# A routed mixture-of-experts model on one core: transposition in its own PSUM bank, shared outputs moved, bulk one-hots, weights in two transfers

## The edit

Turned chunk c goes to PSUM bank 4 + (c - 1) % 4, the bank of the output four blocks back, and the wait follows it. The one-hot matrices are made by a few broadcast operations in place of one per column group; the sign of the second table is multiplied in on ScalarE, and the second table is built at block 2 in place of block 7. The shared outputs are computed ahead of the first turn, while the first gather runs, copied to SBUF by ScalarE, and their bias is folded into the experts' second biases. Blocks 8 to 13 leave into a second buffer, without waits for scatters. Each block's weights come in two transfers of 256 KB, and the loads of blocks 4 to 7 wait until the first gather has landed. ScalarE issues half of the read-back.

```diff
@@ -34,7 +34,8 @@
...
 PEEL = 2
-TABLE_AT = 7
+TABLE_AT = 2
+PARTS = 3
 RING = 4
@@ -309,6 +311,7 @@
...
         ring = ring + [last_slot]
+        ysb2, = carve(R4[:, NG * D:], [[U, D]])
         xg, = carve(R4[:, 2 * NI * D:], [[NCH, D]])
@@ -400,9 +403,13 @@
...
                 e = sp.value_load(bexp[0:1, at], min_val=0, max_val=E1 - 1)
-                sp.dma_start(ring[j], a["experts_w"][bass.ds(e, 1)].rearrange("o p f -> (o p) f")).then_inc(s[f"w_in{j}"], 16)
+                both = a["experts_w"][bass.ds(e, 1)].rearrange("o p f -> (o p) f")
+                for half in (slice(0, F1), slice(F1, F1 + 4 * D)):
+                    sp.dma_start(ring[j][:, half], both[:, half]).then_inc(s[f"w_in{j}"], 16)
             for j in range(U):
+                if j == U // 2:
+                    sp.wait_ge(s["g_in0"], 16)
                 load(j, slice(j, j + 1))
@@ -425,10 +432,9 @@
...
             for c, (lo, hi) in enumerate(TAIL):
-                for k in range(2):
-                    for g, end, r in even(lo, hi):
-                        src = yrow_dram[k * N + 128 * g:k * N + 128 * (end - 1) + r].rearrange("(g p) d -> p g d", p=r)
-                        sp.dma_start(yl[0:r, k * NG + g:k * NG + end, :], src).then_inc(s[f"yl_in{c}"], 16)
+                for g, end, r in even(lo, hi):
+                    src = yrow_dram[128 * g:128 * (end - 1) + r].rearrange("(g p) d -> p g d", p=r)
+                    sp.dma_start(yl[0:r, g:end, :], src).then_inc(s[f"yl_in{c}"], 16)
             result = out.rearrange("b t d -> (b t) d")
@@ -734,22 +740,23 @@
...
                 r = rows(j % NG)
-                pe.wait_ge(s["tabs_in"], j + 1)
+                if j % (NJ // PARTS) == 0:
+                    pe.wait_ge(s["tabs_in"], j // (NJ // PARTS) + 1)
                 last = mm(PS[:, 6, 0:NCH], ohA[0:r, j, :], ohB[0:r, j, 0:NCH], start=j == 0, stop=j == NJ - 1)
             last.then_inc(s["tab_ps"], 1)
-            keep_warm(1, 7)
-
-            def shared_out(g):
-
+            for g in range(NG):
                 for c in range(2):
-                    mm(PS[0:rows(g), g // 4, (g % 4) * 128:(g % 4 + 1) * 128], s1[:, c, gc(g)], ws2[:, c, :],
-                       start=g % 4 == 0 and c == 0, stop=False, skip_group_check=True)
+                    last = mm(PS[0:rows(g), g // 4, (g % 4) * 128:(g % 4 + 1) * 128], s1[:, c, gc(g)], ws2[:, c, :],
+                              start=c == 0, stop=c == 1)
+                if g % 4 == 3 or g == NG - 1:
+                    last.then_inc(s["sh_ps"], 1)
+            keep_warm(3, 3)
...
                 pe.wait_ge(s[f"g_in{c % RING}"], 16 * (c // RING + 1))
-                tr(PS[:, 4 + c % RING, 0:n], xg[0:n, c, :], ident[0:n, 0:n]).then_inc(s["t_ps"], 1)
+                tr(PS[:, 4 + (c - 1) % RING, 0:n], xg[0:n, c, :], ident[0:n, 0:n]).then_inc(s["t_ps"], 1)
@@ -770,19 +777,20 @@
...
             pe.wait_ge(s["slt_rd"], 2)
+            pe.wait_ge(s["sh_sb"], 3)
             turn(0)
             for b in range(PEEL * U):
-                if b >= RING - 1:
-                    pe.wait_ge(s["ysbs"], b + 2)
+                if b >= RING:
+                    pe.wait_ge(s["ysbs"], b + 1)
                 if b == TABLE_AT:
-                    pe.wait_ge(s["ohps"], NJ)
+                    pe.wait_ge(s["ohps"], 2)
                     for j in range(NJ):
                         r = rows(j % NG)
-                        last = mm(PS[:, 4 + (b + 1) % RING, 256:256 + NCOL], ohP[0:r, j, :], ohQ[0:r, j, :], start=j == 0, stop=j == NJ - 1)
+                        last = mm(PS[:, 4 + b % RING, 256:256 + NCOL], ohP[0:r, j, :], ohQ[0:r, j, :], start=j == 0, stop=j == NJ - 1)
                     last.then_inc(s["tabp_ps"], 1)
...
                     turn(b + 1)
-                pe.wait_ge(s[f"w_in{b % U}"], 16 * (b // U + 1))
+                pe.wait_ge(s[f"w_in{b % U}"], 32 * (b // U + 1))
                 if b < NCH:
@@ -792,7 +800,7 @@
...
                 for j in range(U):
-                    pe.wait_ge(s[f"w_in{j}"], it * 16 + 16)
+                    pe.wait_ge(s[f"w_in{j}"], it * 32 + 32)
                     first(j, bass.ds(it * U + j, 1))
@@ -812,19 +820,17 @@
...
             for g in range(NG):
-                shared_out(g)
-            for g in range(NG):
                 if g % 4 == 0:
...
                 last = mm(PS[0:rows(g), g // 4, (g % 4) * 128:(g % 4 + 1) * 128], cmbT[0:E1, gc(g)], b2all[:, :],
-                          start=False, stop=g % 4 == 3 or g == NG - 1, skip_group_check=True)
+                          start=True, stop=True)
                 if g % 4 == 3 or g == NG - 1:
-            keep_warm(7, 10)
+            keep_warm(7, 16)
@@ -1026,13 +1032,25 @@
+            act.wait_ge(s["x_out"], 16)
+            for g in range(3):
+                lo, hi = 4 * g, min(4 * g + 4, NG)
+                r = rows(hi - 1)
+                act.wait_ge(s["sh_ps"], g + 1)
+                nc.scalar.activation(base2[0:r, lo:hi, :], PS[0:r, g, 0:(hi - lo) * D].rearrange("p (b d) -> p b d", d=D),
+                                     ACT.Copy).then_inc(s["sh_sb"], 1)
+            act.wait_ge(s["ohps"], 1)
+            for j in range(NJ):
+                last = nc.scalar.activation(ohQ[:, j, :], ohQ[:, j, :], ACT.Copy, scale=signed[:, j:j + 1])
+            last.then_inc(s["ohps"], 1)
+
             act.wait_ge(s["blks"], 4)
-            def leave(j):
-
-                nc.scalar.activation(ysb[:, j, :], PS[:, 4 + j % RING, 128:256], ACT.Copy).then_inc(s["ysbs"], 1)
+            def leave(j, to):
+
+                nc.scalar.activation(to[:, j, :], PS[:, 4 + j % RING, 128:256], ACT.Copy).then_inc(s["ysbs"], 1)
@@ -1045,9 +1063,7 @@
...
                     act.wait_ge(s["y_ps"], b - 1 + U)
-                    if b - 2 >= U:
-                        act.wait_ge(s[f"yr_out{(b - 2) % RING}"], 16 * ((b - 2 - U) // RING + 1))
-                    leave((b - 2) % U)
+                    leave((b - 2) % U, ysb if b - 2 < U else ysb2)
             with act.Fori(PEEL, act_trips) as it:
@@ -1056,16 +1072,25 @@
...
                     nc.scalar.activation(ixs[:, k:k + 1], tabp[:, bass.ds(it * U + (j - 2), 1)], ACT.Copy)
-                    leave(k)
+                    leave(k, ysb)
             for k in (U - 2, U - 1):
...
                 nc.scalar.activation(ixs[:, k:k + 1], tabp[:, bass.ds(act_trips * U + (k - U), 1)], ACT.Copy)
-                leave(k)
+                leave(k, ysb)
             for g in range(3):
...
                 nc.scalar.activation(cmbT[0:E1, part], PS[0:E1, (4, 5, 3)[g], 0:part.stop - part.start], ACT.Copy).then_inc(s["cmb_sb"], 1)
+
+            act.wait_ge(s["cmbs"], 1)
+            for q in range(RING):
+                act.wait_ge(s[f"yr_out{q}"], act_trips * (16 * U // RING))
+                act.sem_inc(s["sp_rd"], 1)
+            for c, (lo, hi) in enumerate(TAIL):
+                for g, end, r in even(lo, hi):
+                    src = yrow_dram[N + 128 * g:N + 128 * (end - 1) + r].rearrange("(g p) d -> p g d", p=r)
+                    act.dma_start(yl[0:r, NG + g:NG + end, :], src).then_inc(s[f"yl_in{c}"], 16)
@@ -1345,6 +1370,7 @@
...
             v.tensor_scalar(tri_dn[:, :], cst[0:E1, C_TRI:C_TRI + E1], -1.0, None, ALU.mult)
+            v.tensor_tensor(b2all, b2all, bs2[0:E1, :], ALU.add)
             v.tensor_scalar(tri_cap[:, :], cst[0:E1, C_TRI:C_TRI + E1], float(CAP), None, ALU.mult).then_inc(s["bfc"], 1)
@@ -1396,20 +1422,23 @@
...
                 link(v.tensor_scalar(slot[:, 2, :], slot[:, 1, :], MAGIC, -MAGIC, ALU.add, ALU.add))
-                link(v.scalar_tensor_tensor(slot[:, 3, :], slot[:, 2, :], -float(CAP), slot[:, 0, :], ALU.mult, ALU.add))
-
-            def one_hot(j, row, block, n, ident_of):
-
-                v.tensor_scalar(row[:, j, :], iot16[:, :], slot[:, 3, j:j + 1], None, ALU.is_equal)
-                return v.tensor_scalar(block[:, j, 0:n], iot16[:, 0:n], slot[:, 2, j:j + 1], ident_of[:, j:j + 1], ALU.is_equal, ALU.mult)
+                v.tensor_copy(slotb[:, 1, :], slot[:, 2, :])
+                link(v.scalar_tensor_tensor(slotb[:, 0, :], slot[:, 2, :], -float(CAP), slot[:, 0, :], ALU.mult, ALU.add))
...
             dve.wait_ge(s["ids"], 1)
-            for j in range(NJ):
-                one_hot(j, ohA, ohB, NCH, token).then_inc(s["tabs_in"], 1)
+            v.tensor_tensor(ohB[:, :, 0:NCH], spread(iot16[:, 0:NCH], 1, NJ), spread(slotb[:, 1, :], 2, NCH), ALU.is_equal)
+            link(v.tensor_copy(idb[:, :], token))
+            v.tensor_tensor(ohB[:, :, 0:NCH], ohB[:, :, 0:NCH], spread(idb[:, :], 2, NCH), ALU.mult)
+            for q_ in range(PARTS):
+                part = slice(q_ * NJ // PARTS, (q_ + 1) * NJ // PARTS)
+                v.tensor_tensor(ohA[:, part, :], spread(iot16[:, :], 1, NJ // PARTS), spread(slotb[:, 0, part], 2, CAP), ALU.is_equal)\
+                    .then_inc(s["tabs_in"], 1)
             dve.wait_ge(s["tab_ps"], 1)
...
             places(2)
```

(32 more changed lines are left out.)

## The computation

```python
def _L1_ffn_ref(x, ln1_g, ln1_b, Wr, codebook, W1, b1, W2, b2, Ws1, bs1, Ws2, bs2, ffln_g, ffln_b, Wf1, bf1, Wf2, bf2):
    ...
    h = _ln(x, ln1_g, ln1_b).reshape(T, D)
    logits = (h @ Wr) @ codebook.T / TEMP
    vals, idx = jax.lax.top_k(jax.nn.softmax(logits, axis=-1), K)
    w = vals / jnp.sum(vals, axis=-1, keepdims=True)
    combine = jnp.zeros((T, E), x.dtype).at[jnp.arange(T)[:, None], idx].set(w)
    eh = jax.nn.silu(jnp.einsum('td,edf->tef', h, W1) + b1)
    eo = jnp.einsum('tef,efd->ted', eh, W2) + b2
    moe = jnp.einsum('te,ted->td', combine, eo)
    shared = (jax.nn.silu(h @ Ws1 + bs1) @ Ws2 + bs2) * SHARED_SCALE
    hmoe = (moe + shared).reshape(B, S, D)
    f = _ln(hmoe, ffln_g, ffln_b)
    f = jax.nn.silu(f @ Wf1 + bf1) @ Wf2 + bf2
    return x + hmoe + f
```

## Where the time went without the edit

| what | value |
| --- | --- |
| median of 3 runs (lowest, highest) | 323.98 us (322.84, 324.9) |
| time of the profiled execution | 324.06 us |
| its span in the profile | 321.5 us |
| granted TensorE clock, mean | 0.92 |
| PE busy (matmuls) | 267.8 us, 83% |
| DVE, ACT, POOL busy | 183.5, 121.7, 129.0 us |
| DMA moved | 37.00 MB, mean 115 GB/s |

### Profiler output for the unedited kernel

One profiled execution on the slowest core, in us unless ns is written; L12 is line 12 of the kernel. 1 busy time (PEld: TensorE's weight loads), 2 busy tenths in 40 slices (PEclk: granted clock), 3 DMA queues, 4 the chain that ended last, 5 costly groups with the idle time before them and its releaser, 6 DMA issues.

```text
span 321.5 us, 5589 instructions
## 1 busy us (share of the span) xinstructions
PE 267.8 (83%) x1681; PEld 223.4 (69%) x1683; DVE 183.5 (57%) x528; ACT 121.7 (38%) x300; POOL 129.0 (40%) x146
## 2 busy tenths in 40 slices
PE   8959586839999999959767667767999999998886
PEld 8747464729878744736547456557999999896765
DVE  2795995288594446888938543443343434308970
ACT  4344747523651621522002211221545454521662
POOL 0660114999920000580277307223555555530110
PEclk9989869957999999995578996999999999999999
DMA  7910000000000000114883544344899989113011
GB/s 279 395 38 0 1 0 0 2 0 0 0 2 0 2 0 1 33 45 127 309 332 113 164 130 139 129 138 142 269 311 305 316 301 307 55 42 106 0 36 33
DMA packets 17502, 37.00 MB, mean 115 GB/s; under 512 B 2879, under 2 KB 9414, under 8 KB 17226
## 3 DMA queue, kind: packets, MB, share of 16 engines
q1 hardware_dynamic: 14826, 33.52, 30.8%
q0 software_dynamic: 2080, 2.15, 2.3%
q10 hardware_dynamic: 576, 1.07, 1.0%
HBM read 34.06 MB, written 4.74 MB: 121 GB/s over the span
## 4 chain that ended last, share of the span: by engine, by line
PE 50%; DVE 30%; ACT 7%; issue 7%; DMA 4%; ACTq 0%; POOL 0%; DVEq 0%; POOLq 0%
PE PS L758 14%; PE PS L765 11%; PE PS L447 3%; DVE R L1427 3%; DMA ssm<-in_ssm 3%; DVE kern L1269 2%; DMA R<-moe_rows,tabd 2%; DVE R L1499 2%; PE PS L752 1%; DVE nw L1524 1%; DVE R L1404 1%; ACT R L1039 1%; PE PS L745 1%; PE PS L637 1%; DVE R L1403 1%
## 5 line engine op out<-in xcount | busy, mean ns | idle before, releaser
L1039 ACT ACTIVATE R<-R 128x512 f32<-128x512 f32 x48 | 30.2, 629 | 86.6 <-DVE R L1427 86.6
L758 PE MATMUL PS<-R 128*128 x384 | 55.4, 290 | 6.8 <-issue 6.8
L1427 DVE TENSOR_TENSOR R<-PS,b1blk 128x512 f32<-128x512 f32 x48 | 33.2, 691 | 45.6 <-PE PS L758 44.7
L758 PEld LDWEIGHTS PS<-R 128*128 128x128 f32 x384 | 49.8, 203 | 9.6 <-issue 9.6
L765 PE MATMUL PS<-R 128*128 128x128 f32 x384 | 52.2, 281 | 0.6 <-ACT R L1039 0.6
L765 PEld LDWEIGHTS PS<-R 128*128 128x128 f32 x384 | 48.1, 197 | 0.8 <-ACT R L1039 0.8
L1659 POOL DMA_INDIRECT moe_out_rows<-R,ixs x32 | 31.4, 981 | 25.6 <-ACT R L1035 23.8
L447 PE MATMUL PS<-cst 128*128 128x256 f32 x98 | 29.2, 451 | 0.0
L1659 POOL DMA_INDIRECT moe_out_rows<-R,tabp x16 | 15.8, 991 | 32.4 <-ACT R L1035 19.9
L1654 POOL DMA_INDIRECT R<-moe_rows,tabd x17 | 17.1, 1007 | 20.3 <-DVE tabd L1411 15.0
L447 PEld LDWEIGHTS PS<-cst 128*128 128x128 f32 x98 | 22.0, 230 | 4.5 <-issue 0.7
(11 more groups left out here) (342 smaller groups left out, 533.5 us busy)
## 6 DMA issues: line engine op xcount, KB each, us to landing
R<-in_experts_w SPq DMA_DIRECT2D x48, 512.0 KB, 4.6
R<-in_L_ffn_W SPq DMA_DIRECT2D x2, 1024.0 KB, 11.8
R<-in_patches SPq DMA_DIRECT2D x2, 512.0 KB, 6.8
R<-moe_out_rows SPq DMA_DIRECT2D x8, 128.0 KB, 2.4
cst<-in_constants SPq DMA_DIRECT2D x1, 725.0 KB, 8.9
moe_rows<-R SPq DMA_DIRECT2D x1, 520.0 KB
residual_rows<-R SPq DMA_DIRECT2D x1, 520.0 KB
R<-in_tok_weights ACTq DMA_DIRECT2D x1, 512.0 KB, 4.0
```

The lines of the kernel that those rows point to most:

```text
L758: last = mm(PS[:, j % RING, c * CAP:(c + 1) * CAP], ring[j][:, c * 128:(c + 1) * 128], xTs[:, bass.ds(begin, CAP)], start=True, stop=True)
L1039: nc.scalar.activation(hs[:, j % RING, :], hpre[:, j % RING, :], ACT.Silu).then_inc(s["hss"], 1)
L1427: v.tensor_tensor(hpre[:, j % RING, :].rearrange("p (c q) -> p c q", c=4), PS[:, j % RING, :].rearrange("p (c q) -> p c q", c=4), bias, AL ...
```

## Expected

The prediction took a serial chain of waits, not an engine, to set the pace where the change acts. Savings of 18 (peeled blocks) + 2 (ahead) + 2 (behind the loop) = 22 us gave 302 us, range 294 to 312.

## On the chip

Run time went down by 7.0%.

The changed kernel takes 301.28 us (median of 4 runs, 300.45 to 301.86) against 323.8 us before (a fourth run has joined the three of the table ahead): ratio 0.9302, 95% interval 0.9264 to 0.9339. The profiled execution took 301.36 us with a span of 299.5 us.

| stretch, us | before | after | difference |
| --- | --- | --- | --- |
| ahead of the first expert matmul | 166.23 | 165.68 | -0.55 |
| sixteen peeled blocks | 57.00 | 32.21 | -24.79 |
| loop, to the last bias | 56.58 | 58.98 | +2.40 |
| behind it | 41.69 | 42.63 | +0.94 |
| span | 321.5 | 299.5 | -22.0 |

The account below looks back on a forecast made before the run.

Parts of the forecast that it names:

- the limit of the sixteen peeled blocks: Peeled blocks: TensorE turns the next rows only after ScalarE evacuates an output; this serial chain makes blocks 3.5 us each.
- one block of slack: Peeled blocks: the turn of block b+1 waits for output b-4 instead of b-3, which breaks the cycle.
- that term: Peeled blocks: bound by TensorE at about 2.1 us each, sixteen take 34 us plus about 4, saving 18 us.
- The turn: Peeled blocks: the transposition adds 0.33 us to the 1.8 us of a block.
- start-up: Peeled blocks: start-up, the table's matmuls and a slow clock at first add about 4 us.
- The second output buffer: Peeled blocks: it lets scatters lag behind the gathers without stopping ScalarE; no separate size given.
- Ahead of the first gather: Bulk one-hots take about 4 us instead of 6.5, so the first gather starts 2.5 us earlier; 2 us kept.
- VectorE builds the second ones before it takes the first gathered rows: Before the first expert block: this order, with ScalarE scaling the one-hots, limits the one-hots' gain to 2 us.
- Behind the loop: Shared outputs of 4.4 us leave TensorE, but reading rows back starts only at 287.3 us; about 2 us counts.
- starved weights: Loop: half-size transfers issue or move too slowly; at 2.6 us a block it loses 26 us, about 328 us; slower 0.04.
- the DMA share: Loop: 267 GB/s at a DMA share of 0.79 leaves room, though not much, for twice as many weight transfers.

## Looking back

### Why the prediction was right, and where its sum was not

**The main cause.** The time fell by 22.5 us because the transposition no longer waits for the output three blocks back. In the kernel before, this one edit alone gave 301.26 us, against 301.28 us for the whole change; the whole change without it took 326.9 us (the first and the last of these are single runs, but 22 to 26 us lie far outside the spread of a few us). The turned chunk still shares a bank with an output, now that of the block four back, which ScalarE has copied out by then. The prediction had named this wait as the limit of the sixteen peeled blocks, and one block of slack as enough to break the cycle. That was right: PE is busy for 31.9 of their 32.2 us, against 40.7 of 57.0 before.

**The size of that term.** The prediction gave the peeled blocks 38 us (2.1 us each, and 4 us for start-up, table and a slow clock) and a gain of 18 us (from 56.3 us; cut at the first matmuls of blocks 0 and 16 they took 57.0); they take 32.2 us and gain 24.8 us. Two parts were mis-sized. The turn was charged with the 0.33 us of its record, but a peeled block comes every 1.90 us and a loop block every 1.79 us: the turn costs 0.11 us, since its record overlaps those of its neighbours. And start-up, with the table's matmuls and the slower clock at first, adds less than 2 us to sixteen times 1.9 us (30.4 us), in place of 4. The second output buffer, which the prediction thought would keep ScalarE from stopping, was not needed: with the bank alone and one buffer the blocks took 34.1 us.

**Ahead of the first gather.** The prediction counted 2 us. From the first step of the table (VectorE's products with the places) to the first expert matmul the stretch did fall from 19.20 to 16.97 us, by 2.2 us (by 1.3 to 2.2 us in the six kernels with the bulk one-hots). The span shows only 0.55 us of it, because that step itself came 1.7 us later: the part ahead of 143 us is not quite the same in both kernels. Of the 1.7 us, 1.0 is there from the start: the load of one input (`ssm`), which the first steps wait for, landed 9.2 to 9.8 us after its issue in all six kernels with the change's other parts, and 8.2 to 8.3 us in the two without. Why is open. Another 0.2 us appears behind the sum of the two biases that the change gives VectorE at 137.6 us; the rest is not traced to a cause.

What keeps the bulk one-hots from giving more is also in the trace, and the prediction had named it: VectorE builds the second ones before it takes the first gathered rows. These were turned 2.1 us earlier than before (162.04 against 164.15 us), but VectorE scaled them no earlier (164.45 against 164.49), and the first expert matmul waited 2.60 us for VectorE. The prediction's 2 us were a fair size for what was left.

The bulk one-hots also slow a gather: VectorE's one of 2.56 us reads two tensors in SBUF, and the gather that GpSimd prepares beside it (the third, which reads its row numbers in SBUF) takes 3.15 us in place of 1.00. It serves a later block, which TensorE reaches without idle time, so no run shows that this costs anything. The Trainium skill, "SBUF — State Buffer", section "Who interferes with whom", says that a VectorE instruction with two SBUF inputs contends with a GpSimd instruction that reads SBUF; the trace agrees, with 3.15 against 1.00 us.

**Behind the loop.** The prediction expected 2 of the 4.4 us of shared outputs to count. None did: the stretch from VectorE's last bias in the loop to the end grew by 0.94 us, from 41.69 to 42.63. The shared outputs had been on the path all the same. Before, VectorE's adds of the bias outputs waited for TensorE, and the weighted sum started right behind them, 12.14 us after the last bias. In the changed kernel the adds end 4.1 us sooner (7.97 us after the last bias), but the sum now waits for the read-back, the first pieces of which landed at 11.92 us, and starts at 12.02. With 4.3 us of idle matmuls put back in the place of the shared outputs it started at 12.04 us, again right behind the adds, although those pieces had landed at 10.34 us; the whole stretch was 1.36 us shorter. From these landings some 1.7 us were there to be gained (an estimate: 12.14 less 10.34 and the 0.1 us from landing to sum), and two things took them.

First, the read-back was issued later after the last scatter's start: 3.4 to 3.9 us in the five kernels whose VectorE adds the bias outputs just behind that scatter, 2.2 us in the three where these adds come later. That the adds delay the scatter is inferred from this coincidence, not shown; TensorE's matmuls for the second biases move with them. Second, with less to do TensorE stood idle for 2.95 us instead of 1.50 before the last network, whose first matmuls then ran at a mean granted clock of 0.57, so mostly at the lower of its two levels (1.2 GHz), and took 3.43 instead of 1.99 us. With the idle matmuls they followed 0.66 us of idle time and took 1.99 us at a granted clock of 1.00.

**The loop.** The prediction named starved weights as the strongest way to be slower, at 2.6 us a block. The mechanism is real and its size was far smaller: the 31 steps from block 16 to block 47 take 57.8 us in place of 55.4. SyncE needs 1.82 to 2.0 us to issue the two halves of a block's weights (in the trace mostly 0.51 to 0.56 us from the first half to the second, and 1.31 to 1.45 from there to the next block's first, longer where a trip of eight blocks ends), and a block's matmuls take 1.79 us; so the ring drains, and longer steps begin only after thirteen steps at full pace. From there on a step takes 1.92 us on average, and SyncE's pairs of issues 1.91. With one issue a block, of 4 KB or of 2 KB pieces, the loop took 55.4 us again and SyncE waited for slots. The prediction had looked at the DMA share for room; the room that was missing was in the issuing engine, which the prediction had named (transfers that "issue or move so slowly") but not counted. The Trainium skill, "DMA: Bandwidth & Descriptors", section "Issuing engines are not separate DMA queues", calls the sequencer's time to initiate a DMA usually small relative to the DMA itself; here an issue takes 0.95 us on average against 3.6 us (median) from a half's issue to its landing, so it is about a quarter and not small. Since many transfers are under way at once, it was the issue that set the pace.

**So the sum was right by offsetting errors.** Forecast: 18 + 2 + 2 = 22 us. Measured in the spans: 24.8 from the peeled blocks and 0.55 ahead of them, less 2.4 in the loop and 0.9 behind it, 22.0 us. That the total came within 1 us of the forecast is luck; that the peeled blocks carry it is not. What the change adds beside the bank cancels out: against the kernel with the bank alone it gains 0.9 us ahead of the first matmul and 1.9 us in the peeled blocks (32.2 against 34.1 us), and gives back 2.4 us in the loop and 1.0 us behind it.

### What to carry to other kernels

Where several engines each sit idle for a part of every block and none is busy throughout, look for the shared buffer that closes the cycle; one more block of slack there was worth the whole gain of 22 us, and all the other edits together nothing that could be told from noise (301.28 against 301.26 us). Cutting a transfer in two costs the issuing engine's time: compare issue time per block with the work per block before splitting. Before taking work off a path, look at what ends next: here 4 us taken from TensorE moved the weighted sum by 0.1 us, because the read-back, which then ended last, landed hardly sooner, and the idle time that was left cost TensorE its full clock.

### What the runs showed of the hardware that was not expected

- Two transfers of 64 partitions each moved the weights at 235 GB/s with a DMA share of 0.96, where two transfers of 128 partitions and half the columns moved 269 GB/s at 0.83; the 31 steps of the loop took 67.6 us in place of 57.8. SyncE also needed longer to issue them: 2.19 us a pair on average in place of 1.91.
- A gather prepared by GpSimd took 3.15 us beside a VectorE one-hot over 2,304 elements with both inputs in SBUF, and mostly 1.00 us otherwise (1.25 the first, 1.41 beside a one-hot over 1,584 elements); the same in the profiles of all six kernels with this one-hot (3.14 to 3.15 us).
- A transposition whose record lasts 0.27 to 0.33 us added only 0.11 us to a block's time.
